# Last block of an eight-turn kernel: the experts' low-rank inner product in single passes of split activations, finished in the next turn

## Chip, cores and metric

One core of a Trainium2 chip runs the whole program. The metric is the device time of one execution in microseconds, as the median of several. Smaller is better.

## What is computed

The reference chains four layers over eight sequences of 512 tokens with 128 features: an attention without a score matrix, a feed-forward net with quantised operands, a causal softmax attention with 16 heads, and a mixture of eight experts. Only the last one matters here:

```python
t = nx.reshape(-1, Dq)                       # normalised tokens, D=128
probs = softmax(t @ gate_w.T)                # E=8 experts, the best K=2 are kept, weights renormalised
base1 = t @ w1.T ; base3 = t @ w3.T          # F=512
h1 = base1[None] + 2 * einsum('etr,efr->etf', einsum('td,erd->etr', t, a1), b1)     # R=16
h3 = base3[None] + 2 * einsum('etr,efr->etf', einsum('td,erd->etr', t, a3), b3)
act = silu(h1) * h3
out_e = einsum('etf,df->etd', act, w2) + 2 * einsum('etr,edr->etd', einsum('etf,erf->etr', act, a2), b2)
out = einsum('te,etd->td', weights, out_e)
```

The inner product `act · a2` is the one whose form is changed. It has 8 x 16 = 128 rows.

## The kernel before

The last block is the function `ffn1`. One turn handles one sequence, so there are eight turns, 0 to 7 (`in_pairs`: turn 0, a loop of three bodies of two turns, turn 7). All five engines run their own list of instructions in the order in which the code writes them, and meet only through semaphores. There is no scheduler: what stands earlier in an engine's function runs earlier, and a wait holds everything behind it on that engine.

A turn has eight steps n = 0 to 7. `STEPS` names for each step a quarter f of the 512 hidden features and a slot s, the first or second chosen expert of each token: (0,0), (1,0), (0,1), (1,1), (2,0), (3,0), (2,1), (3,1). In the text "act n", "silu n", "weight n" stand for what an engine does in step n:

- TensorE, `hidden`: twelve products of 512 columns in steps with s = 0, six in steps with s = 1. They are products of the type fp32r, each of one pass, in threes (`halves`, L1229 to L1231): high weights by low data, high by high, low by high. They fill the two banks of the quarter.
- ScalarE, L2127: the silu of the first bank into `sg`.
- VectorE, L2230: that times the second bank, into `acts`, which occupies `PRE_sb`.
- GpSimd, L2164: times the expert's weight `W`, in place; after a step with s = 1 it adds the two slots into `asum` (L2167).

Beside this, turn i prepares turn i + 1: TensorE transposes the next tokens (`turn_x`, after step 0), forms the gate's logits and the low-rank products `u` (after step 1), transposes the selection (after step 4) and spreads it to four masks (after steps 5 and 6). ScalarE and VectorE keep each of them: ScalarE `keep_logits`, `keep_u`, `keep_selection` and `keep_mask` (L2115, masks 0 and 1 after silu 5, masks 2 and 3 after silu 6). VectorE ranks the experts (`rank_experts`, ten short steps from L1288 on), keeps the low half of `u` (L2178), picks the two experts (`select`, eight short steps from L1304 on, between act 2 and act 3) and multiplies `u` by the masks into `umh` and `uml` (L2186 and L2191, three of the four after act 7). The next turn's first low-rank products on TensorE (those that read `qS` and `kS`) wait for all of them.

A turn ends with the inner product `down_low_rank` on TensorE: eight products of 512 columns of full fp32 (L2036 with `asum` for the first bank, L2039 with the second slot's `acts` for the second), into PSUM banks 2 and 3, which must be free of masks 2 and 3. VectorE's `mask_c` (two products with the masks, one sum; L2196, L2199) turns the two banks into `cm`. The product `down` (L2047, L2048) with `w2t` and `b2t` comes in the next turn after step 1, and VectorE adds it to the result (`add_out`, L2204), which SyncE stores.

Turn 0 is fuller: VectorE also normalises two groups of tokens (`apply`, four instructions at L116 each, after act 2 and after act 6), and GpSimd computes a normalisation factor in seven small operations ahead of weight 4.

Of the kernel before, what the change touches and what calls it, by code (L numbers as in the profile page):

```python
# [15 lines left out]
P = 128  # L16
# [1914 lines left out]
def ffn1(nc, g, out):  # L1931
# [9 lines left out]
    with ExitStack() as ctx:  # L1941
# [6 lines left out]
        sg = sb("sg_d", [P, 2, S])  # L1948
        acts = g.PRE[:, :].rearrange("p (s f n) -> p s f n", s=2, f=NF)
        asum = sb("asum", [P, NF, S])  # L1950
        cm, cd = sb("cm", [P, S]), sb("cd", [P, S])
        w3, b3 = ([sb(n + part, [P, F1], F32R) for part in "hl"] for n in ("w3", "b3"))
        split = [(g.w3t, w3), (g.b3t, b3)]
# [10 lines left out]
        const_high, const_low = sem("w3_high"), sem("w3_low")  # L1964
        MASK_BANKS = (1, 0, 2, 3)
# [19 lines left out]
        def _(pe):  # L1985
# [43 lines left out]
            def down_low_rank(i):  # L2029

                for f in range(NF):
                    pe.wait_ge(asum_ready, i * 4 + f + 1)
                    if f == 0 and not is_seq(i, LAST):

                        pe.wait_ge(m_kept, i * 4 + 7)
                    nc.tensor.matmul(PS[:, 2, :], g.a2t[:, f, :], asum[:, f, :], start=(f == 0), stop=(f == NF - 1))  # L2036
                    if f == 0 and not is_seq(i, LAST):
                        pe.wait_ge(m_kept, i * 4 + 8)
                    ins = nc.tensor.matmul(PS[:, 3, :], g.a2t[:, f, :], acts[:, 1, f, :], start=(f == 0), stop=(f == NF - 1))  # L2039
                ins.then_inc(c_ready, 1)  # L2040

            def down(i):
                pe.wait_ge(cm_ready, i + 1)
                for t in range(NT):
                    ts_ = slice(t * P, (t + 1) * P)
                    for f in range(NF):
                        nc.tensor.matmul(PS[:, 1, ts_], asum[:, f, ts_], g.w2t[:, f, :], start=(f == 0), stop=False)  # L2047
                    ins = nc.tensor.matmul(PS[:, 1, ts_], cm[:, ts_], g.b2t[:, :], start=False, stop=True)  # L2048
# [21 lines left out]
            def turn(i, slot):  # L2070
                first, last = is_seq(i, 0), is_seq(i, LAST)
                for n in range(8):
# [11 lines left out]
                    if n == 1:  # L2084
                        if not last:
                            ex.logits(pe, i + 1, 1 - slot)
                            low_rank(i + 1, 1 - slot)
                        if not first:
                            down(i - 1)
# [5 lines left out]
                down_low_rank(i)  # L2095

            pe.wait_ge(ex.const_low, len(ex.split))
            in_pairs(pe, turn)
            down(LAST)

        @block.scalar
        def _(act):
# [17 lines left out]

            def turn(i, slot):
                first, last = is_seq(i, 0), is_seq(i, LAST)
                for n, (f, s) in enumerate(STEPS):
# [6 lines left out]
                    if last:  # L2130
                        continue
                    if n == 0:
                        ex.keep_x(act, i + 1, 1 - slot)
                    elif n == 1:
                        ex.keep_logits(act, i + 1)
                        keep_u(i + 1)
                    elif n == 2:
                        ex.second_weight(act, i + 1)
                    elif n == 4:
# [5 lines left out]
            for whole, (high, low) in split:  # L2145
                nc.scalar.activation(high[:], whole[:], ACT.Copy).then_inc(const_high, 1)
# [6 lines left out]
        def _(pool):  # L2153
# [4 lines left out]

            def turn(i, slot):
                for n, (f, s) in enumerate(STEPS):  # L2160
# [12 lines left out]
        def _(dve):  # L2173
# [19 lines left out]
            def mask_c(i, slot):  # L2193
                dve.wait_ge(c_ready, i + 1)
                for dst, k, bank in ((cm, 0, 2), (cd, 1, 3)):
                    nc.vector.scalar_tensor_tensor(out=dst[:, :], in0=M[:, slot, k, :], scalar=2.0, in1=PS[:, bank, :],  # L2196
                                                   op0=ALU.mult, op1=ALU.mult).then_inc(cm_steps, 1)
                dve.wait_ge(cm_steps, i * 2 + 2)
# [26 lines left out]

            def turn(i, slot):
# [167 lines left out]
```

## Time and profile before

| | us |
|---|---|
| median of 3 runs | 998.54 (995.51 to 999.68) |
| the profiled execution | 999.71 |
| its span in the profile | 997.8 |
| turns 0 to 7 in that span | from about 711 to the end |

| engine | busy over the whole span | instructions |
|---|---|---|
| TensorE | 879.4 us, 88% | 6457 |
| VectorE | 751.7 us, 75% | 1499 |
| ScalarE | 524.2 us, 53% | 772 |
| GpSimd | 456.1 us, 46% | 601 |

The span is the time from the first to the last instruction that the hardware profiler saw on the core; the execution's own time is 1.9 us longer. The shares are means over stages with different limits, and the change lies in the last 290 us alone. In a timeline each line has a start in us from the span's start, a duration, the engine, the line of the kernel, what is written and read, and in brackets the idle time before it with what ended it.

### The profile page before, as it was taken

To read this page: it belongs to the slowest core of one execution; us is meant where nothing else is said; L and a number is where in the kernel's file an instruction comes from. 1 tells how busy PE (TensorE), PEld (TensorE's weight loads), DVE (VectorE), ACT (ScalarE), POOL (GpSimd) and SP (SyncE) were. 2 spreads that over 40 slices of the span, in tenths; PEclk is the share of its full clock that TensorE was granted. 3 is DMA by queue.
4 is the path that set the end of the run, shared out by engine and by line. 5 is a ranking of instruction groups with operands and counts; after the bars stand their busy time and mean duration, and the time that the engine had idled before them with its cause. 6 is when DMAs were issued, how large, how long until landed. Compare 5 with 4: busy or idle time off the path is not lost. (4 is left out here: it accounts for less than half of the span.)

```text
span 997.8 us, 18285 instructions
## 1 busy us (share of the span) xinstructions
PE 879.4 (88%) x6457; PEld 580.3 (58%) x6457; DVE 751.7 (75%) x1499; ACT 524.2 (53%) x772; POOL 456.1 (46%) x601
## 2 busy tenths in 40 slices
PE   5799999997777784689999999997979999999997
PEld 4677777783565553444444444443547767766775
DVE  4888889967899993878888888987676656656642
ACT  4577777896345354257776677767522223132210
POOL 4122222224566666226556656535563454355343
PEclk9899999999899999779999999999999999999999
DMA  9100000000000005554344434300000000000000
GB/s 284 59 11 11 11 11 11 11 1 0 5 1 11 1 11 117 130 128 100 90 98 111 97 81 98 79 4 13 12 0 22 1 22 21 21 0 21 11 11 11
DMA packets 35637, 43.33 MB, mean 43 GB/s; under 512 B 4825, under 2 KB 27769, under 8 KB 35569
## 3 DMA queue, kind: packets, MB, share of 16 engines
q1 hardware_dynamic: 35569, 42.43, 17.3%
q8 instruction: 42, 0.69, 0.3%
q14 instruction: 26, 0.21, 0.1%
HBM read 21.21 MB, written 15.07 MB: 36 GB/s over the span
## 5 line engine op out<-in xcount | busy, mean ns | idle before, releaser
L1709 ACT ACTIVATE PT<-PS 128x1024 f32<-128x1024 f32 x160 | 162.9, 1022 | 67.8 <-PE PS L1493 67.6
L1763 POOL TENSOR_SCALAR_AFFINE_SELECT PT<-PT 128x256 f32<-128x256 f32 (+1 forms) x224 | 97.6, 451 | 131.7 <-ACT PT L1709 129.7
L2164 POOL TENSOR_TENSOR PRE_sb<-PRE_sb,VA 128x512 f32<-128x512 f32 x64 | 82.4, 1289 | 140.2 <-DVE PRE_sb L2230 140.1
L2127 ACT ACTIVATE sg_d<-PS 128x512 f32<-128x512 f32 x64 | 38.3, 598 | 176.7 <-PE PS L1231 176.7
L2230 DVE TENSOR_TENSOR PRE_sb<-sg_d,PS 128x512 f32<-128x512 f32 x64 | 43.4, 686 | 79.2 <-ACT sg_d L2127 77.8
L426 ACT ACTIVATE E<-PS,m 128x512 f32<-128x512 f32 x128 | 85.7, 690 | 28.3 <-PE PS L314 19.6
L1478 PE MATMUL PS<-kS,qS 48*128 48x384 bf16 (+3 forms) x512 | 74.5, 315 | 24.0 <-DVE spread L1923 9.7
L1800 DVE TENSOR_REDUCE negm<-PS 128x2 f32<-128x1024 f32 x64 | 77.9, 1223 | 23.3 <-PE PS L1482 21.7
L1508 PE MATMUL PS<-PT,VA 128*32 128x512 f32 (+3 forms) x1024 | 89.3, 444 | 1.8 <-POOL PT L1763 1.7
L471 POOL TENSOR_SCALAR Qs<-Qs 128x1024 f32<-128x1024 f32 x32 | 34.3, 1071 | 106.9 <-ACT Qs L407 106.9
L1803 DVE TENSOR_REDUCE negm<-PS 128x2 f32<-128x768 f32 x64 | 61.1, 954 | 12.7 <-PE PS L1482 12.4
L1493 PE MATMUL PS<-qS,kS 51*128 51x384 bf16 (+3 forms) x512 | 63.7, 307 | 3.9 <-DVE negm L1804 1.8
L342 PE MATMUL PS<-Qs,AW 128*128 128x512 f32 x128 | 58.9, 605 | 5.2 <-DVE PRE_sb L596 5.2
L1493 PEld LDWEIGHTS PS<-qS,kS 51*128 51x128 bf16 x512 | 17.3, 94 | 77.0 <-issue 36.1
L329 PEld LDWEIGHTS PS<-xs_sb,KB 128*128 128x128 f32 x448 | 58.7, 191 | 4.7
L1482 PEld LDWEIGHTS PS<-halves 64*128 64x128 bf16 x1024 | 49.1, 99 | 20.3 <-issue 3.1
L329 PE MATMUL PS<-xs_sb,KB 128*128 128x128 f32 x448 | 59.0, 275 | 0.0
L1482 PE MATMUL PS<-halves 64*128 64x128 bf16 (+1 forms) x1024 | 58.8, 210 | 0.0
L604 DVE SCALAR_TENSOR_TENSOR KB<-E,PS 128x512 f32<-128x512 f32 x64 | 42.5, 685 | 17.8 <-ACT E L426 16.3
L402 ACT ACTIVATE Qs<-Qs,eps_c,ks 128x512 f32<-128x512 f32 x64 | 51.7, 814 | 2.5 <-DVE ks L540 2.5
L849 PE MATMUL PS<-low_space_sb,xT_sb 128*128 128x352 f32 x128 | 45.4, 502 | 8.5 <-DVE hh L1131 7.4
L1478 PEld LDWEIGHTS PS<-kS,qS 48*128 48x128 bf16 x512 | 25.6, 97 | 43.6 <-DVE negm L1800 13.9
(310 smaller groups left out, 2276.0 us busy)
## 6 DMA issues: line engine op xcount, KB each, us to landing
qk_rows<-parts SPq DMA_DIRECT2D x32, 192.0 KB, 2.8
qS<-qk_rows SPq DMA_DIRECT2D x32, 192.0 KB, 4.3
kS<-qk_rows SPq DMA_DIRECT2D x32, 192.0 KB, 4.5
xs_sb<-XN_sb SPq DMA_DIRECT2D x23, 256.0 KB, 2.3
qk_rows<-parts SPq DMA_DIRECT2D x32, 128.0 KB, 2.8
X_sb<-in_x_dram SPq DMA_DIRECT2D x8, 256.0 KB, 5.9
qk_rows<-parts SPq DMA_DIRECT2D x32, 64.0 KB, 2.5
out_dram<-X_sb SPq DMA_DIRECT2D x8, 256.0 KB, 2.3
```

Source lines behind the costliest of these rows:

```text
L329: ins = nc.tensor.matmul(PS[:, 4 + c // 4, (c % 4) * P:(c % 4 + 1) * P], KB[:, t, c * P:(c + 1) * P], x_rows(i)[:, t, :], start=(t == 0), ...
L342: ins = nc.tensor.matmul(PS[:, 6, :], AW[:, c, :], Qs[:, slot, c, :], start=(c == 0), stop=(c == NC0 - 1))
L426: nc.scalar.activation(E[:, u % RING, :], PS[:, RING_BANKS[u % RING], :], ACT.Exp, bias=m1[:, 0:1]).then_inc(e_ready, 1)
L1478: nc.tensor.matmul(bank[:, col:col + W], q[:, k * P:(k + 1) * P], key[:, 0:W], start=True, stop=False)
L1482: ins = nc.tensor.matmul(PS[:, 1 + 2 * ring_pair + j % 2, end - P + 64 * half:end], halves[rows, half, :], halves[rows, 2 + half, 64 * hal ...
L1493: ins = nc.tensor.matmul(PS[:, 1 + 2 * ring_pair + j % 2, col:col + W], key[:, kt * P:(kt + 1) * P], q[:, kt * P:S], start=True, stop=True)
L1508: ins = nc.tensor.matmul(PS[32 * j:32 * j + 32, 7, kt * P:S], VA[:, slot, kt, 4 * quad + j, :], PT[:, quad % 2, u, c:c + W], start=(kt == ...
L1709: nc.scalar.activation(PT[:, quad % 2, u, :], PS[:, b:b + 2, :].rearrange("p b n -> p (b n)"), ACT.Exp).then_inc(exp_ready, 1)
L1763: nc.gpsimd.affine_select(out=v, in_=v, pattern=[[0, 4 if u == 4 else 2], [1, P]], compare_op=ALU.is_ge, fill=0.0, base=0, channel_multipl ...
L1800: ins = nc.vector.tensor_reduce(negm[:, 3, :, 2 * quad + u], PS[:, b:b + 2, :], AX.X, ALU.max, negate=True)
L1803: nc.vector.tensor_reduce(negm[:, 2, :, pair], PS[:, b:b + 2, 0:384], AX.X, ALU.max, negate=True)
L2164: nc.gpsimd.tensor_tensor(acts[:, s, f, :], acts[:, s, f, :], W[:, slot, s, :], ALU.mult).then_inc(weighted, 1)
```

## The change

The inner product is formed from both slots' activations apart, each split into a high and a low half. ScalarE copies an activation to fp32r (`high_of`), GpSimd subtracts that from it (`low_of`), and TensorE forms for each quarter and slot high by `a2` high, high by `a2` low, low by `a2` high: 24 products of one pass where eight of full fp32 stood. Since the first bank now holds the first slot alone and not the sum, the second mask becomes the sum of the two (`whole_mask`, VectorE, once a turn). The product is cut in two: `c_begin` (16 products) at the turn's end, and `c_rest` (8) after step 0 of the next turn; `mask_c` moves there too, ahead of `keep_x_low`. `down` moves from step 1 to step 3 of the next turn, and `add_out` with it. `add_slots` puts the sums into the buffers of `w1t`, `b1t`, `w3t`, `b3t`, which are no longer needed, and waits for the `down` that read them last. `sg`, `cm` and `cd` move to free space in `VA`. Three new constants' halves (`a2h`, `a2l`) are made in turn 0.

```diff
+            def c_part(f, of_high, first=False, final=False):
+                for k in range(2):
+                    bank, a2h, a2l = PS[:, 2 + k, :], a2[0][:, f, :], a2[1][:, f, :]
+                    if of_high:
+                        nc.tensor.matmul(bank, a2h, high[k][:, f, :], start=first, stop=False, skip_group_check=True)
+                        ins = nc.tensor.matmul(bank, a2l, high[k][:, f, :], start=False, stop=False, skip_group_check=True)
+                    else:
+                        ins = nc.tensor.matmul(bank, a2h, low[k][:, f, :], start=False, stop=final, skip_group_check=True)
+                return ins
+
+            def c_begin(i):
+                if not is_seq(i, LAST):
+                    pe.wait_ge(m_kept, i * 4 + 8)
...
+                for f in range(2):
+                    pe.wait_ge(act_low, i * 8 + f + 3)
+                    c_part(f, True, first=(f == 0))
+                    c_part(f, False)
+                pe.wait_ge(act_high, i * 8 + 7)
+                c_part(2, True)
+
+            def c_rest(i):
+                pe.wait_ge(act_low, i * 8 + 7)
+                c_part(2, False)
+                pe.wait_ge(act_high, i * 8 + 8)
+                c_part(3, True)
+                pe.wait_ge(act_low, i * 8 + 8)
+                c_part(3, False, final=True).then_inc(c_ready, 1)
...
             def down(i):
-                pe.wait_ge(cm_ready, i + 1)
                 for t in range(NT):
...
+                        if t == 0:
+                            pe.wait_ge(asum_ready, i * 4 + f + 1)
...
+                    if n == 0 and not first:
+                        c_rest(i - 1)
...
+                    elif n == 3 and not first:
+                        down(i - 1)
...
-                down_low_rank(i)
+                c_begin(i)
...
+            def high_of(i, n):
+                f, s = STEPS[n]
...
+                act.wait_ge(weighted, i * 8 + n + 1)
+                nc.scalar.activation(high[s][:, f, :], acts[:, s, f, :], ACT.Copy).then_inc(act_high, 1)
...
                     elif n in (5, 6):
-                        keep_mask(i + 1, 1 - slot, 2 * n - 10)
-                        keep_mask(i + 1, 1 - slot, 2 * n - 9)
+                        if not last:
+                            keep_mask(i + 1, 1 - slot, 2 * n - 10)
+                            keep_mask(i + 1, 1 - slot, 2 * n - 9)
+                        high_of(i, n - 1)
+                    elif n == 7:
+                        high_of(i, 6)
+                        high_of(i, 7)
...
+            def low_of(i, n):
+                f, s = STEPS[n]
+                pool.wait_ge(act_high, i * 8 + n + 1)
+                nc.gpsimd.tensor_tensor(low[s][:, f, :], acts[:, s, f, :], high[s][:, f, :].bitcast(F32), ALU.subtract).then_inc(act_low, 1)
...
-                    if s == 1:
-                        pool.wait_ge(weighted, i * 8 + n + 1)
-                        nc.gpsimd.tensor_tensor(asum[:, f, :], acts[:, 0, f, :], acts[:, 1, f, :], ALU.add).then_inc(asum_ready, 1)
+                    if n in (1, 2, 5, 6):
+                        low_of(i, n - 1)
+                    elif n in (3, 7):
+                        low_of(i, n - 1)
+                        low_of(i, n)
+                        add_slots(i, n // 2 - 1)
+                        add_slots(i, n // 2)
...
+            def whole_mask(slot):
+                nc.vector.tensor_tensor(M[:, slot, 1, :], M[:, slot, 1, :], M[:, slot, 0, :], ALU.add).then_inc(cm_steps, 1)
```

Two places show how the order moves. The first is ScalarE in the second half of turn 0 (the loop's turns have the same order), from silu 5 to the turn's end. Before (L2127 is the silu, L2115 keeps masks 0 and 1 in `parts` and masks 2 and 3 in `VA`):

```order
L2127 ACTIVATE sg_d<-PS 128x512
L2115 ACTIVATE parts<-PS 128x512 x2
L2127 ACTIVATE sg_d<-PS 128x512
L2115 ACTIVATE VA<-PS 128x512 x2
L2127 ACTIVATE sg_d<-PS 128x512
```

Changed (the silu is L2161, the masks L2142, and L2153 is `high_of`):

```order
L2161 ACTIVATE VA<-PS 128x512
L2142 ACTIVATE parts<-PS 128x512 x2
L2153 ACTIVATE act_high<-PRE_sb 128x512
L2161 ACTIVATE VA<-PS 128x512
L2142 ACTIVATE VA<-PS 128x512 x2
L2153 ACTIVATE act_high<-PRE_sb 128x512
L2161 ACTIVATE VA<-PS 128x512
L2153 ACTIVATE act_high<-PRE_sb 128x512 x2
```

A copy of an activation's high half now stands between silu 5 with its masks and silu 6, and one between silu 6 with its masks and silu 7; the first of them is that of step 4.

The second place is GpSimd in the last turn, whole. Before (L2164 weights an activation, L2167 adds the slots):

```order
L2164 TENSOR_TENSOR PRE_sb<-PRE_sb,VA 128x512 x3
L2167 TENSOR_TENSOR asum<-PRE_sb 128x512
L2164 TENSOR_TENSOR PRE_sb<-PRE_sb,VA 128x512
L2167 TENSOR_TENSOR asum<-PRE_sb 128x512
L2164 TENSOR_TENSOR PRE_sb<-PRE_sb,VA 128x512 x3
```

Changed, from weight 3 to weight 6 (L2221 weights, L2209 is `low_of`, L2214 adds the slots):

```order
L2221 TENSOR_TENSOR PRE_sb<-PRE_sb,VA 128x512
L2209 TENSOR_TENSOR act_low<-PRE_sb,act_high 128x512 x2
L2214 TENSOR_TENSOR w1t_sb<-PRE_sb 128x512
L2214 TENSOR_TENSOR b1t_sb<-PRE_sb 128x512
L2221 TENSOR_TENSOR PRE_sb<-PRE_sb,VA 128x512 x2
L2209 TENSOR_TENSOR act_low<-PRE_sb,act_high 128x512
L2221 TENSOR_TENSOR PRE_sb<-PRE_sb,VA 128x512
```

Between weight 3 and weight 4 stood one operation, a sum. Now four stand there, two low halves and two sums. A turn has 20 operations of this size on GpSimd instead of 12.

## Rows read from the trace of the kernel before

**Rows 1.** The page's head.
```profile
span 997.8 us, 18285 instructions
```
**Rows 2.** Chain that ended last, two turns' ends: start, duration, what.
```profile
846.94 0.86 PE PS L2036 x2
...
881.43 0.86 PE PS L2036 x2
```
**Rows 3.** Timeline of TensorE, one middle turn.
```profile
853.88 0.39 PE L1230 MATMUL PS<-xTh_d,w1h 128*128 128x512 f32 x1
...
856.21 0.39 PE L1231 MATMUL PS<-qS,b3l 128*128 128x512 f32 x1
...
856.79 0.48 PE L1229 MATMUL PS<-xTl_d,w1h 128*128 128x512 f32 x1
...
860.92 0.47 PE L1229 MATMUL PS<-xTl_d,a1h 128*128 128x512 f32 x1
...
866.78 0.48 PE L1229 MATMUL PS<-kS,b1h 128*128 128x512 f32 x1
...
873.31 0.39 PE L1253 MATMUL PS<-identb,sel 128*22 128x128 bf16 x4 [0.42 <-DVEq L1315]
```
**Rows 4.** Timeline of VectorE, the same turn.
```profile
861.33 1.51 DVE L1288 TENSOR_TENSOR xT_sb<-lg 128x256 f32<-128x256 f32 x1
862.76 0.41 DVE L1289 TENSOR_TENSOR xT_sb<-lg 128x256 f32<-128x256 f32 x1
...
865.63 1.22 DVE L2178 SCALAR_TENSOR_TENSOR low_space_sb<-PS,low_space_sb 128x1024 f32<-128x1024 f32 x1
...
869.09 0.69 DVE L2230 TENSOR_TENSOR PRE_sb<-sg_d,PS 128x512 f32<-128x512 f32 x1 [1.21 <-ACT sg_d L2127]
...
873.36 1.28 DVE L2230 TENSOR_TENSOR PRE_sb<-sg_d,PS 128x512 f32<-128x512 f32 x2 [0.15 <-DVE sel L1313]
...
882.10 0.69 DVE L2230 TENSOR_TENSOR PRE_sb<-sg_d,PS 128x512 f32<-128x512 f32 x1 [1.45 <-ACT sg_d L2127]
...
884.97 1.21 DVE L2191 TENSOR_TENSOR kS<-low_space_sb,PS 128x1024 fp32r<-128x1024 f32 x1
```
**Rows 5.** Timeline of GpSimd, the same turn.
```profile
861.26 1.30 POOL L2164 TENSOR_TENSOR PRE_sb<-PRE_sb,VA 128x512 f32<-128x512 f32 x1 [1.86 <-DVE PRE_sb L2230]
...
869.85 1.29 POOL L2164 TENSOR_TENSOR PRE_sb<-PRE_sb,VA 128x512 f32<-128x512 f32 x1 [7.29 <-DVE PRE_sb L2230]
```
**Rows 6.** Line L1308 in turns 1 to 6: durations in ns, least/median/most.
```profile
L1308 DVE TENSOR_SCALAR wt<-gap_tanh x6: 154/1270/1270, 766.6 to 938.9; 128x4 f32<-128x4 f32 x6
```
**Rows 7.** Timeline of ScalarE, the same turn.
```profile
877.20 0.60 ACT L2127 ACTIVATE sg_d<-PS 128x512 f32<-128x512 f32 x1 [2.87 <-PE PS L1231]
877.70 1.08 ACT L2115 ACTIVATE parts<-PS 128x512 bf16<-128x512 f32 x2
```
**Rows 8.** Timeline of ScalarE, ahead of turn 0.
```profile
710.51 0.63 ACT L2146 ACTIVATE w3h<-w3t_sb 128x512 fp32r<-128x512 f32 x1 [2.89 <-PEq L1349]
```
**Rows 9.** Timeline of all engines, turn 0 and the start of turn 1.
```profile
732.44 1.28 DVE L2230 TENSOR_TENSOR PRE_sb<-sg_d,PS 128x512 f32<-128x512 f32 x2
...
735.93 0.20 POOL L124 TENSOR_SCALAR vare_sb<-mv_sb 128x4 f32<-128x4 f32 x1
...
739.53 3.76 POOL L2164 TENSOR_TENSOR PRE_sb<-PRE_sb,VA 128x512 f32<-128x512 f32 x3
...
741.26 3.71 DVE L116 TENSOR_SCALAR XN_sb<-X_sb,mv_sb,factor_sb 128x128 f32<-128x128 f32 x4
...
750.98 0.40 PE L1229 MATMUL PS<-kS,b1h 128*128 128x512 f32 x1
```
**Rows 10.** A half-microsecond window: length, TensorE busy, granted clock, DMA share, GB/s.
```profile
733.50:734.00 0.50, 0.50 (x2) 0.50 0.00 0
```
**Rows 11.** Timeline of TensorE, the end of turn 7 and what follows.
```profile
978.73 1.02 PE L2036 MATMUL PS<-asum,a2t_sb 128*128 128x512 f32 x2
...
987.99 1.16 PE L2047 MATMUL PS<-w2t_sb,asum 128*128 128x128 f32 x8 [2.10 <-DVE cm L2199]
```

More of the change, by code:

```diff
@@ L2027, in hidden @@
                 ins.then_inc(h_ready, 1)
[L2029 to L2040, printed above, removed]
+            def c_part(f, of_high, first=False, final=False):
[10 more added lines that the diff above has]
+                    pe.wait_ge(m_kept, i * 4 + 8)
+                if is_seq(i, 0):
+                    pe.wait_ge(const_low, 3)
+                for f in range(2):
[11 more added lines that the diff above has]
+                c_part(3, False, final=True).then_inc(c_ready, 1)
             def down(i):
-                pe.wait_ge(cm_ready, i + 1)
                 for t in range(NT):
@@ L2083, in turn @@
                         turn_on()
[L2084 to L2089, printed above, removed]
+                    if n == 1 and not last:
+                        ex.logits(pe, i + 1, 1 - slot)
+                        low_rank(i + 1, 1 - slot)
+                    elif n == 3 and not first:
+                        down(i - 1)
                     elif n == 4 and not last:
@@ L2119, in keep_on @@
                 nc.scalar.activation(onT[:, :], PS[:, 1, :], ACT.Copy).then_inc(onT_ready, 1)
+            def high_of(i, n):
+                f, s = STEPS[n]
+                if n == 2 and is_seq(i, 0):
+                    act.wait_ge(const_low, 2)
+                act.wait_ge(weighted, i * 8 + n + 1)
+                nc.scalar.activation(high[s][:, f, :], acts[:, s, f, :], ACT.Copy).then_inc(act_high, 1)
             def turn(i, slot):
@@ L2229, in turn @@
                     dve.wait_ge(silu_ready, i * 8 + n + 1)
+                    if not first:
+                        dve.wait_ge(asum_ready, i * 4 - 3 + f)
                     nc.vector.tensor_tensor(acts[:, s, f, :], sg[:, n % 2, :], PS[:, 5 + 2 * (f % 2), :], ALU.mult).then_inc(act_ready, 1)
@@ L2237, in turn @@
                         apply(LAST)
-                    if n == 0 and not last:
-                        ex.keep_x_low(dve, i + 1, 1 - slot)
-                    elif n == 1:
-                        if not last:
-                            ex.rank_experts(dve, i + 1)
-                            keep_u_low(i + 1)
-                        if not first:
+                    if n == 0:
+                        if first:
+                            whole_mask(0)
+                        else:
+                            mask_c(i - 1, 1 - slot)
+                        if not last:
+                            ex.keep_x_low(dve, i + 1, 1 - slot)
+                    elif n == 1 and not last:
+                        ex.rank_experts(dve, i + 1)
+                        keep_u_low(i + 1)
+                    elif n == 3:
+                        if first:
+                            split_low(2)
+                        else:
                             add_out(i - 1)
@@ L2253, in turn, with split_low @@
                         mask_u_low(i + 1, 1 - slot, 1)
-                mask_c(i, slot)
-            for n, (whole, (high, low)) in enumerate(split):
+                        whole_mask(1 - slot)
+            def split_low(n):
+                whole, (whole_high, whole_low) = split[n]
                 dve.wait_ge(const_high, n + 1)
-                nc.vector.tensor_tensor(low[:], whole[:], high[:].bitcast(F32), ALU.subtract).then_inc(const_low, 1)
+                nc.vector.tensor_tensor(whole_low[:], whole[:], whole_high[:].bitcast(F32), ALU.subtract).then_inc(const_low, 1)
+            split_low(0)
+            split_low(1)
             in_pairs(dve, turn)
+            mask_c(LAST, LAST % 2)
             add_out(LAST)
```

50 lines of the change are left out of this document (35 added, 15 removed).

## The prediction

> **What bounds the kernel now.** I read the page first (its 88% for TensorE is a mean and decides nothing), then the chain of waits, then the timeline of one middle turn engine by engine. In the chain the same product at a turn's end returns after 34.49 us (881.43 less 846.94), and nearly everything between is TensorE's [rows 2]. The timeline agrees: the only wait of some size on TensorE in that turn is 0.42 us for the selection [rows 3]. So a middle turn is TensorE's work. The other engines follow with slack. The question is what slack is left when GpSimd and ScalarE get work that TensorE then waits for.
>
> **What TensorE saves.** Removed are eight products of full fp32 a turn, 0.86 us each, two records in the profile [rows 2]: 6.88. Added are 24 products of one pass. Their price is the step from one fp32r product to the next: (856.21 - 853.88) / 10 = 0.233 us [rows 3], so 5.59. TensorE saves 1.29 us a turn. `down` moves past steps 2 and 3 at the same price; there it covers the waits for act 2 and for the selection. TensorE's own work would then allow a turn of 34.49 - 6.88 + 5.59 - 0.42 = 32.8 us.
>
> **What GpSimd gets.** Back to back its operations of 128x512 follow each other by (3.76 - 1.28) / 2 = 1.24 us, and one takes 1.28 [rows 9]. Twenty are 25 us a turn, under 34. Its share is not the problem, its order is. Weight 4 stands behind low 2, low 3, add 0 and add 1, all behind weight 3, which needs act 3. The copy high 4 needs weight 4, and on ScalarE silu 6 and the keeping of masks 2 and 3 stand behind high 4. `c_begin` on TensorE waits for those masks. Act 3 in turn stands behind ranking and selection, which start from the logits. That closes a ring from one turn's logits to the next turn's.
>
> **The ring, step by step**, from the end of the logits (the next product starts at 860.92 [rows 3]) as time 0:
> - The ranking starts at 0.41 and act 2 can start when the low half of `u` is kept: 865.63 + 1.14 - 860.92 = 5.85 [rows 3, 4]; 1.14 is that instruction's 1.22 less the 0.08 by which followers overlap.
> - In it lies a hold. The first ranking step took 1.51 us, its twin 0.41 [rows 4]; it began 0.07 after weight 1 began on GpSimd and ended 0.28 after that ended [rows 4, 5]. Hold: 1.10. With the change low 0 follows weight 1 at once. I add a second hold of 1.10 (bounds 0 and 1.28, one GpSimd operation; I take the measured one). 6.95.
> - Act 2 to act 3: 873.36 - 869.09 = 4.27 [rows 4], kept, since low 1 takes the place of add 0 beside it. 11.22.
> - Act 3 to weight 3: 869.85 - 869.09 = 0.76 [rows 4, 5]. Weight 4 starts five operations later, 6.20, and ends after 1.28. 19.46.
> - High 4: a copy of that form took 0.63 [rows 8]; I estimate 0.05 for the hand-over, as in the 0.07 after acts. Silu 6 at 20.1.
> - Masks 2 and 3 kept: 877.70 + 1.08 - 877.20 = 1.58 [rows 7]. `c_begin` starts at 21.7 and takes 16 x 0.233 = 3.7: 25.4. The first three products of the next step 0: 26.2.
> - Beside it: silu 6, two masks, high 5 and silu 7 are 1.5 + 0.6, act 7 another 0.63, then act 7 and the four instructions at the end of which `uml` is whole, 884.97 + 1.21 - 882.10 = 4.08 [rows 4]: 26.9. TensorE waits for that, to 26.95.
> - Nine products (2.10), `c_rest` (8 x 0.233 = 1.86), transposes (856.79 - 856.44 = 0.35, 856.44 being one step after 856.21), step 1 with the logits (860.92 - 856.79 = 4.13) [rows 3]: 35.4.
>
> So the ring is 35.4 us where TensorE alone needs 32.8. The turn gets 0.9 us **longer**, and TensorE stands idle 1.9 us before `c_begin` and 0.7 in step 0.
>
> A rule of the Trainium skill (SBUF — State Buffer, section "Who interferes with whom") says that a VectorE instruction with two inputs in SBUF contends with a GpSimd instruction that reads SBUF, and that the one that starts second blocks until the first ends. By that rule low 0 holds one ranking step as weight 1 does, and the sum is as it stands; if the held step of 1.51 us were something else that low 0 doesn't repeat, the ring would be 34.3.
>
> **Turn 0.** Act 3 was at 732.44 [rows 9]; the second hold makes it 733.54. The subtraction for `a2l` follows at once and reads two tiles as the held step did; it is as large as an act (0.69), so I let weight 3 wait for its end, 734.83. Four operations on, add 1 starts at 739.79 and ends at 741.07. The factor chain is 739.53 - 735.93 = 3.60 [rows 9], so weight 4 runs from 744.67 to 745.95 and silu 6 starts at 746.63. Act 6 is at 747.26; 0.60 later `apply` takes its 3.71 [rows 9]; act 7 is at 751.57 and `uml` whole at 755.65. TensorE goes on at 755.70, against 750.98 before [rows 9]: **+4.7**. The copy for `a2h` and `whole_mask` lie in idle time of their engines (VectorE has 5 us at a turn's end, after 884.97 + 1.21, before act 0) and cost nothing; without that cover each would cost about 0.7.
>
> **The sum.** +4.7 in turn 0. `c_rest` ahead of turn 1's logits: +1.9. Five rings between the logits of turns 1 and 6, 5 x 0.9: +4.5. From those of turn 6 to the low-rank products of turn 7: before, 34.49 less what lies from 854.35 (two steps after 853.88) to 860.92 [rows 2, 3], 27.92; now 26.95: -1.0. `c_rest` in turn 7: +1.9. `mask_c` now stands ahead of `keep_x_low`, which the logits wait for; 0.2 + 2.1 + 0.75 of it fit the 3.2 us of transposes and step 1, but only just.
>
> The end: before, 997.8 - 978.73 = 19.07 from the last hidden product [rows 1, 11]. Now GpSimd runs weight 5, low 4, weight 6, low 5, weight 7, low 6 and low 7 after act 5. The last ends 0.2 + 0.63 + 0.76 + 6 x 1.24 + 1.28 = 10.3 after step 5, which is 7.3 after step 7 (twelve products, 3.0). Two products, 0.5; hand-over 0.2; `mask_c` 2.1, as the 2.10 of idle time before `down` [rows 11]; then 9.81 as before less the first four products of `down`, 0.9, which now run before: 19.0. Change -0.1.
>
> Total: 4.7 + 1.9 + 4.5 - 1.0 + 1.9 - 0.1 = +11.9 against the profiled execution's 999.71, so 1011.6. The median shown is 1.2 below that execution; the forecast for the median is **1010**. Half a per cent, 5 us, is about what a measurement of this kernel can tell from no change.
>
> **The rivals.**
> A. *The ring and the clock.* After its stall in turn 0 TensorE was granted half speed, 1.2 of 2.4 GHz [rows 10], for about 3.5 us of work, so some 1.75 us were lost. It also happened in `down` after 2.10 us idle, not in the middle turns, where waits are under half a microsecond. The ring has 2.6 us of idle time a turn. If the clock falls in each of six turns and the wait for `uml` takes back 0.7 of 1.75, that adds 6 us; without it 10: 1016 to 1020. Against it: the two stalls are apart. Chance 0.14.
> B. *Low 0 holds nothing* (it comes between steps that don't need what it takes): ring 34.3, seven times 1.1 less: 1002, no change that can be told. Chance 0.13.
> C. *The other side: VectorE's short steps start first and GpSimd gives way.* Then the 1.10 of the ranking goes, and the 1.12 of a selection step (1270 against 154 ns [rows 6]) as well. The ring is 32.1, under TensorE's 32.8. Faster by 5 us needs a ring under about 33, turn 0 gaining too. Turn 0 keeps about +1, as `apply` loses two such holds; five turns are -8.5, the way to turn 7's low-rank products -3.5, `c_rest` twice +3.8: about -7, and 991. Its mechanism is a sentence in the same section of the Trainium skill: issue order, not the kind of operation, decides who blocks. Against it: the holds in the trace fell on VectorE. Chance 0.08.
> D. *The change isn't what it says*: the order of instructions shows that it is. No chance of its own.
> The ring as written keeps 0.62. A remainder of 0.03 is for more holds than I count, slower still.
>
> **The numbers.** The forecast is the likeliest case, 1010; with GpSimd at 1.22 to 1.28 us an operation and the hand-overs twice or half, it spans 1003 to 1017. The range of 998 to 1021 takes in B and A and leaves out C and the remainder. Slower by over 0.5% (above 1003.5): 0.62 of the ring, A and the remainder, less a little, 0.77. Same: B and that little, 0.14. Faster: C and a bit of luck, 0.09.
>
> **What the profile would show.** Right: TensorE idle before `c_begin`, released by ScalarE's mask, about 1.9 us in each middle turn; turn ends 35 to 36 us apart; weight 4 back to back behind add 1; high 4 and silu 6 right behind weight 4; the selection's wait of 0.42 gone; two held ranking steps. Products of 0.23 us where 0.86 stood. Wrong: turn ends 33 us apart, or no wait before `c_begin`; A, if the granted clock falls in middle turns; B, if one ranking step alone is held.

## The result and the profile after

| | before | after |
|---|---|---|
| median, us | 999.11 (995.51 to 1005.88) | 1011.12 (1009.66 to 1015.92) |
| span of the profiled execution | 997.8 | 1007.6 |

The ratio is 1.0135, with a 95% interval of 1.0105 to 1.0165: **slower by 1.35%**. By the medians of the four executions of each it is 12.0 us, 1.2%. One execution each of e1_adds_last (4016.87 us) and of e6_low_mask_early (2854.56 us) lies far outside the rest: the ranges and ratios below leave it out, the medians 1004.32 and 995.82 hold it and would be 1004.07 and 993.98 without it. The page's head of after, the answer to [rows 1], with TensorE's own line:

```profile
span 1007.6 us, 18631 instructions
...
PE 874.9 (87%) x6521; PEld 595.4 (59%) x6521; DVE 770.6 (76%) x1508; ACT 559.8 (56%) x837; POOL 537.2 (53%) x665
```

TensorE is busy 4.5 us less than before (874.9 against 879.4) and the program takes longer: the amount of TensorE's work no longer set the time. The waits of TensorE from 750 us to the end (us in total, times, longest) say for what it stands:

```profile
PE PS L2037 <- ACT VA L2142: 13.6, 6, 2.4
PE PS L1229 <- DVE kS L2252: 3.1, 4, 1.3
PE PS L2040 <- POOL act_low L2209: 1.8, 1, 1.8
PE PS L2070 <- POOL b3t_sb L2214: 0.7, 1, 0.7
```

The first line is `c_begin`, released by ScalarE's keeping of masks 2 and 3, in turns 1 to 6. The second is the low half of the masked operand, in the next step 0. Both were named ahead. TensorE's timeline of one middle turn, which answers to [rows 3]:

```profile
867.58 0.17 PE L1238 MATMUL PS<-gwh,xTl_d 128*128 128x8 f32 x1
...
890.32 0.50 PE L2037 MATMUL PS<-act_high,a2h 128*128 128x512 f32 x1 [2.20 <-ACT VA L2142]
...
895.53 0.47 PE L1229 MATMUL PS<-kS,b1h 128*128 128x512 f32 x1 [0.57 <-DVE kS L2252]
```

Follow the ring back from there. VectorE after the logits, as in [rows 4]:

```profile
869.24 0.42 DVE L1288 TENSOR_TENSOR xT_sb<-lg 128x256 f32<-128x256 f32 x1
869.58 1.52 DVE L1289 TENSOR_TENSOR xT_sb<-lg 128x256 f32<-128x256 f32 x1
871.13 1.39 DVE L1290 TENSOR_TENSOR xT_sb<-xT_sb,before_sb 128x256 f32<-128x256 f32 x1
872.55 0.42 DVE L1291 TENSOR_TENSOR xT_sb<-xT_sb 128x256 f32<-128x256 f32 x1
...
875.66 0.68 DVE L2297 TENSOR_TENSOR PRE_sb<-VA,PS 128x512 f32<-128x512 f32 x1
...
879.86 0.69 DVE L2297 TENSOR_TENSOR PRE_sb<-VA,PS 128x512 f32<-128x512 f32 x1 [0.23 <-DVE sel L1313]
```

Two ranking steps are held instead of one. GpSimd, as in [rows 5]:

```profile
869.26 1.55 POOL L2221 TENSOR_TENSOR PRE_sb<-PRE_sb,VA 128x512 f32<-128x512 f32 x1 [3.68 <-DVE PRE_sb L2297]
870.77 1.46 POOL L2209 TENSOR_TENSOR act_low<-PRE_sb,act_high 128x512 fp32r<-128x512 f32 x1
...
880.63 1.29 POOL L2221 TENSOR_TENSOR PRE_sb<-PRE_sb,VA 128x512 f32<-128x512 f32 x1 [1.70 <-DVE PRE_sb L2297]
881.88 2.53 POOL L2209 TENSOR_TENSOR act_low<-PRE_sb,act_high 128x512 fp32r<-128x512 f32 x2
884.37 1.29 POOL L2214 TENSOR_TENSOR w1t_sb<-PRE_sb 128x512 f32<-128x512 f32 x1
885.62 1.27 POOL L2214 TENSOR_TENSOR b1t_sb<-PRE_sb 128x512 f32<-128x512 f32 x1
886.86 2.50 POOL L2221 TENSOR_TENSOR PRE_sb<-PRE_sb,VA 128x512 f32<-128x512 f32 x2
```

From weight 3 (880.63) GpSimd goes on without a gap through low 2, low 3, add 0 and add 1 to weight 4, the first of the last two. ScalarE, as in [rows 7], waits for that with high 4, then has silu 6 and the masks:

```profile
888.18 0.63 ACT L2153 ACTIVATE act_high<-PRE_sb 128x512 fp32r<-128x512 f32 x1 [2.71 <-POOL PRE_sb L2221]
888.71 0.58 ACT L2161 ACTIVATE VA<-PS 128x512 f32<-128x512 f32 x1
889.19 1.08 ACT L2142 ACTIVATE VA<-PS 128x512 f32<-128x512 f32 x2
```

The masks end at 890.27, `c_begin` starts at 890.32. The forecast's own clock starts at the end of the logits, 867.58 + 1.25 = 868.83 (1.25 is 860.92 less the logits' first start of before, 859.67). On it:

| us after the logits | forecast | measured |
|---|---|---|
| act 2 | 6.95 | 6.83 |
| act 3 | 11.22 | 11.03 |
| end of weight 4 | 19.46 | 19.3 |
| `c_begin` | 21.7 | 21.49 |
| products that need `uml` | 26.95 | 26.70 |
| next logits' end | 35.4 | 35.20 |

The table leaves out the clock. The first logits product starts at 760.29, 796.19, 832.26, 867.58, 902.78 and 938.93, so the five rings are 35.90, 36.07, 35.32, 35.20 and 36.15. The granted clock of the four microseconds behind each `c_begin` (length, TensorE, its weight loads, VectorE, ScalarE, GpSimd, then clock, DMA share, GB/s):

```profile
782.50:786.50 4.00, 3.41 (x9) 2.69 (x10) 2.71 (x4) 2.17 (x5) 4.00 (x4) 0.57 0.00 0
820.00:824.00 4.00, 4.00 (x12) 3.11 (x11) 4.00 (x5) 1.26 (x2) 4.00 (x4) 0.57 0.01 2
855.50:859.50 4.00, 4.00 (x19) 3.14 (x17) 3.40 (x4) 1.52 (x4) 4.00 (x4) 1.00 0.00 0
890.50:894.50 4.00, 4.00 (x18) 3.29 (x19) 3.20 (x4) 1.52 (x4) 4.00 (x5) 1.00 0.00 0
926.00:930.00 4.00, 4.00 (x12) 3.12 (x11) 3.34 (x4) 1.54 (x4) 4.00 (x4) 0.57 0.00 0
```

A value between 0.5 and 1.00 is a mean over a stretch that holds both levels, 1.2 and 2.4 GHz. In these three turns TensorE is granted 1.2 GHz for a part of the time behind the stall, and they are the rings of 35.90 to 36.15. Behind the `c_begin` of turn 6 (961.69) the clock stayed at 1.00.

### The profile page after: what moved, and what is told of

Its sections match the earlier page's. It is cut to its first block and busy times, and to the rows that moved or that the text cites. A ratio compares the mean times of both kernels' runs of the same rounds, so it can differ in the third digit from the quotient of the medians.

```text
span 1007.6 us, 18631 instructions
## 1 busy us (share of the span) xinstructions
PE 874.9 (87%) x6521; PEld 595.4 (59%) x6521; DVE 770.6 (76%) x1508; ACT 559.8 (56%) x837; POOL 537.2 (53%) x665
## 5 line engine op out<-in xcount | busy, mean ns | idle before, releaser
L2221 POOL TENSOR_TENSOR PRE_sb<-PRE_sb,VA 128x512 f32<-128x512 f32 x64 | 84.0, 1317 | 79.1 <-DVE PRE_sb L2297 79.1
L2297 DVE TENSOR_TENSOR PRE_sb<-VA,PS 128x512 f32<-128x512 f32 x64 | 43.9, 686 | 88.4 <-ACT VA L2161 86.6
L2153 ACT ACTIVATE act_high<-PRE_sb 128x512 fp32r<-128x512 f32 x64 | 40.4, 631 | 94.1 <-POOL PRE_sb L2221 94.1
L2209 POOL TENSOR_TENSOR act_low<-PRE_sb,act_high 128x512 fp32r<-128x512 f32 x64 | 83.7, 1318 | 0.0
L2161 ACT ACTIVATE VA<-PS 128x512 f32<-128x512 f32 x64 | 38.0, 594 | 52.9 <-PE PS L1231 52.6
```

Of the source, the lines that this page charges most:

```text
L2209: nc.gpsimd.tensor_tensor(low[s][:, f, :], acts[:, s, f, :], high[s][:, f, :].bitcast(F32), ALU.subtract).then_inc(act_low, 1)
L2221: nc.gpsimd.tensor_tensor(acts[:, s, f, :], acts[:, s, f, :], W[:, slot, s, :], ALU.mult).then_inc(weighted, 1)
```

## The experiments

Twelve kernels were run, each beside the kernel before. "Ring" is the distance of the first logits products of neighbouring turns.

### Taking the change apart

**e1_adds_last.** All four sums behind low 7, so that weight 4 follows low 3:

```diff
-                        add_slots(i, n // 2 - 1)
-                        add_slots(i, n // 2)
+                        if n == 7:
+                            for k in range(NF):
+                                add_slots(i, k)
```

> The changed kernel with the four sums of the slots (add 0 to add 3) all behind low 7, so that weight 4 follows low 3 at once. The same work on every engine, in another order on GpSimd. Theory R (the ring logits, ranking, act 3, weight 3, GpSimd's queue, weight 4, high 4, silu 6, masks, c_begin): weight 4 comes 2 x 1.25 = 2.5 us earlier, the ring falls from 35.2 to 32.7, and TensorE's own 32.8 to 33.3 bounds the turn; six turns and turn 0 give 12 to 16 us back: 995 to 999 us, level with the kernel before or a little under it. TensorE's wait for masks ahead of c_begin all but gone. Theory T (the loss lies in what TensorE does itself: c_rest ahead of the logits, down behind step 3): no change, 1011 us, turn ends 35.2 us apart.

Measured: 1004.32 us (998.57 to 1006.89), ratio 1.004 (1.0017 to 1.0063). The rings are 33.13 to 33.29, as the theory has it (32.8 to 33.3), and the waits at `c_begin` in the middle turns, 13.6 us in all, are gone. What TensorE waits for now is:

```profile
PE PS L1229 <- DVE kS L2253: 6.0, 7, 2.8
PE PS L1238 <- DVE xTl_d L1277: 2.0, 6, 0.6
PE PS L2040 <- POOL act_low L2209: 1.8, 1, 1.8
PE PS L2070 <- POOL w3t_sb L2214: 1.2, 1, 1.2
```

So the two sums ahead of weight 4, 1.25 us each, held the ring: without them it is 2.1 us shorter than the change's undisturbed 35.26, and then the low masks and the low half of x end the waits. The median is above the 995 to 999 expected; the executions spread over 8 us and the profiled one was the fastest (998.57, mean granted clock 0.965). The four slowest (1005.99 to 1006.89) had a mean clock of 0.957 to 0.961; no trace of one was taken, so where they lost their time is not shown.

**e2_before_down3**, the down product alone, in the kernel before. `down` and `add_out` in step 3 there (with two halves of `asum`), no split:

```diff
-                        if not first:
-                            down(i - 1)
+                    elif n == 3 and not first:
+                        down(i - 1, 1 - slot)
```

> The kernel before with one part of the change alone: down and add_out in step 3 of the next turn instead of step 1 (asum is doubled, since it is still read when the next turn's sums are written). Theory R: down covers the waits of 0.42 and 0.39 us for the selection and act 3, nothing of the ring is in this kernel, so six turns get about 0.8 us shorter: 994 to 996 us, turn ends about 33.7 us apart. Theory T: the later place costs, 999 us or more.

Measured: 991.28 us (988.90 to 993.58), ratio **0.9902** (0.9875 to 0.993). Every ring is 33.29 where it was 34.42 to 34.51, and TensorE waits for nothing between 757 and 925 us. In the same stretch of the kernel before it waited for two things in each of five turns, for the selection [rows 3] and for act 3:

```profile
PE PS L1229 <- DVE PRE_sb L2230: 2.2, 5, 0.5
PE PS L1253 <- DVEq L1315: 1.7, 5, 0.4
```

The gain a turn is 1.2 us, not the 0.8 expected: the two waits, 3.9 us in five turns or 0.8 a turn, went, and another 0.4 that no row of waits showed. This is the fastest kernel of the study. The change contains this gain and loses it: with it the split costs 1011.12 - 991.28 = 19.8 us by the medians, which come from different rounds, and 2.3% or some 23 us by the ratios 1.0135 and 0.9902.

**e7_down_step1**, the change without it. `down` and `add_out` back in step 1, all else as changed:

```diff
-                    elif n == 3 and not first:
+                    if n == 1 and not first:
                         down(i - 1)
```

> The change with its down product and output sums back in step 1, everything else as changed. Ring: act 2 then waits for silu 2, whose product stands behind the down product on TensorE, and not for the selection; by the gain of 1.2 us a turn that moving it alone brought to the kernel before, a turn is 36 to 37 us instead of 35.7 and the time 1015 to 1019. Rival (the ring sets the turn and the down product moves only within TensorE's idle time): act 2's start hardly moves, a turn stays 35.7, 1010 to 1012.

Measured: 1027.58 us (1025.32 to 1028.07), ratio 1.0288 (1.026 to 1.0316). That is 9 us beyond the top of the expectation. The direction was right (act 2 waits), the size was not. VectorE in a middle turn, whose logits start at 875.68:

```profile
883.76 0.68 DVE L2266 TENSOR_TENSOR X_sb<-X_sb,PS 128x512 f32 x1
885.11 0.69 DVE L2297 TENSOR_TENSOR PRE_sb<-VA,PS 128x512 f32<-128x512 f32 x1 [0.67 <-ACT VA L2161]
```

Act 2 starts 9.43 us after the first logits product, against 875.66 - 867.58 = 8.08 in the change: 1.35 more, since silu 2 stands behind the down product. Besides, the granted clock fell behind `c_begin` in every turn here, so the rings are 37.41 to 37.84 (35.73 on average in the change): 9.2 us over five. From turn 6's `c_begin` to the end it is 1025.7 - 974.84 = 50.86 us against 1007.6 - 961.69 = 45.91: another 4.95, which the expectation had left out. Turn 7 has no ranking that act 2 could wait for, so there the down product alone stands ahead of GpSimd's last operations. By the medians, moving the down product is worth 16.5 us in the changed kernel and 8.3 us in the one before: the two parts of the change are not a sum.

### The links of the ring

**e3_low0_short.** Low 0 works on 8 of its 512 columns and leaves out the rest of that part of the inner product. The rest is filled with zeros once, ahead of the turns:

```diff
+                part = slice(0, 8) if n == 0 else slice(0, S)
-                nc.gpsimd.tensor_tensor(low[s][:, f, :], acts[:, s, f, :], ...
+                nc.gpsimd.tensor_tensor(low[s][:, f, part], acts[:, s, f, part], ...
```

> The changed kernel with low 0 on 8 columns instead of 512 (it leaves out the rest of the low half of step 0's activation). Theory R: GpSimd holds one ranking step and not two, 1.0 to 1.1 us less of the ring in each of six turns and in turn 0: 1003 to 1005 us, turn ends about 34.1 us apart, one ranking step of 1.5 us instead of two. If the second hold is not on the ring (another path is as long), or if low 0 isn't what holds it: 1010 to 1011 us.

Measured: 1003.22 us (1002.15 to 1008.79), ratio 1.0032 (1.0013 to 1.0052); the rings are 34.14 to 34.46. The profiled execution was the slowest of the twelve (1008.79 us), and its excess lies at the start: it reached the seventh product of turn 0 at 717.12, the change's at 710.26, and from there to the end it took 289.6 us against 297.3. One ranking step is held and the next is free:

```profile
836.60 1.28 DVE L1288 TENSOR_TENSOR xT_sb<-lg 128x256 f32<-128x256 f32 x1 [0.37 <-ACT lg L1268]
837.80 0.42 DVE L1289 TENSOR_TENSOR xT_sb<-lg 128x256 f32<-128x256 f32 x1
838.26 0.43 DVE L1290 TENSOR_TENSOR xT_sb<-xT_sb,before_sb 128x256 f32<-128x256 f32 x1
```

The hold by low 0 is real and is on the ring. This is rival B made true by hand, and its ring (34.3) and time (1002) are near those that rival B had.

**e4_high4_later.** High 4 stands behind the masks instead of ahead of silu 6:

```diff
-                        high_of(i, n - 1)
+                        if n == 6:
+                            high_of(i, 4)
+                            high_of(i, 5)
```

> The changed kernel with the copy high 4 behind silu 6 and masks 2 and 3 on ScalarE, next to high 5; GpSimd's order is kept. Theory R: silu 6 and the masks no longer wait for weight 4, so c_begin isn't held; its last part then waits for high 6, which GpSimd's queue still sets (weight 4, weight 5, low 4, weight 6): part of the 2.3 us comes back, I estimate 0.8 to 1.0 us a turn: 1003 to 1006 us. TensorE's wait moves from the first product of c_begin to its third quarter. Theory T: no change, 1011 us.

Measured: 1007.67 us (1006.05 to 1012.08), ratio 1.0077 (1.0048 to 1.0107). That is 3.5 us less than the change where 5 to 8 were expected. The wait moved to high 6, as expected, but stayed longer. TensorE's waits from 750 us:

```profile
PE PS L2037 <- ACT act_high L2153: 9.2, 6, 1.8
PE PS L1229 <- DVE kS L2254: 2.2, 5, 1.0
```

`c_begin` needs high 6, and that needs weight 6, which stands behind weight 4, weight 5 and low 4. The masks were the last link but not the only one.

### What is left once the ring is cut

**e5_factor.** As the first experiment, with turn 0's `factor(LAST)` ahead of weight 3:

```diff
-                    if is_seq(i, 0) and n == 4:
+                    if is_seq(i, 0) and n == 3:
                         factor(LAST)
```

> The four sums behind low 7, as in the first experiment, and the factor chain of turn 0 ahead of weight 3 instead of ahead of weight 4. Ring: in turn 0 the 3.6 us of the factor chain then lie beside the wait for act 3 (VectorE's selection), where GpSimd had 2 to 3 us idle, instead of between weight 3 and weight 4; turn 0 ends about 2 us earlier and nothing else changes: about 2 us under the first experiment, 1001 to 1003. Rival (turn 0's length is set by VectorE's `apply` or by ScalarE, the chain of GpSimd is covered): no change, 1003 to 1005.

Measured: 1001.94 us (997.95 to 1006.38), ratio 1.0045 (1.0028 to 1.0062). From the seventh product of turn 0 (`w3h`) to turn 1's logits it is 46.91 us instead of 48.37, 1.46 less. The two ratios overlap, so the profile shows the gain and the medians alone do not.

**e6_low_mask_early.** In addition `mask_u_low` for slot 0 after act 6 instead of after act 7:

```diff
-                    elif n == 7 and not last:
+                    elif n == 6 and not last:
                         mask_u_low(i + 1, 1 - slot, 0)
+                    elif n == 7 and not last:
```

> As e5_factor, and the low half of the first masked operand is computed after act 6 instead of after act 7, so that the last VectorE instruction ahead of the next turn is done one instruction earlier. TensorE waited 0.55 to 0.85 us for the low halves in step 0 of each turn. Ring: if that wait is on the path that sets the turn's length, a turn is 32.6 instead of 33.2, 3 to 4 us less than e5_factor. Rival (the wait is for the sum of the instructions, not for their order, or low 7 ahead of c_rest takes its place): within 1 us of e5_factor.

Measured: 995.82 us (990.96 to 1002.23), ratio 0.997 (0.9945 to 0.9995). Three rings are 32.10, 32.29 and 32.43, so TensorE alone needs less than the 32.8 of the forecast; two are 35.59 and 35.14. VectorE ahead of the first of the long ones, and GpSimd beside it:

```profile
847.28 8.00 DVE L2290 TENSOR_TENSOR parts<-parts 128x512 bf16<-128x512 bf16 x1
```

```profile
846.18 1.34 POOL L2221 TENSOR_TENSOR PRE_sb<-PRE_sb,VA 128x512 f32<-128x512 f32 x1
847.44 2.58 POOL L2209 TENSOR_TENSOR act_low<-PRE_sb,act_high 128x512 fp32r<-128x512 f32 x2
...
853.66 1.33 POOL L2214 TENSOR_TENSOR b3t_sb<-PRE_sb 128x512 f32<-128x512 f32 x1
```

The whole mask's addition, 0.42 to 0.5 us long when free, took 8.00: from inside weight 7 until just after GpSimd's last sum (853.66 + 1.33 = 854.99), over six operations that follow each other without a gap. TensorE then waited 3.38 us for the low half of x (the first long ring), and its clock was granted at half from 858.5 to 865.5 (the second). Six executions lie between 990.96 and 993.98 and five between 997.67 and 1002.23; the profiled one (998.41) is of the second group. That the first group had no such hold fits, but no trace of one was taken.

This is the fastest kernel with the split, and still slower than e2_before_down3 (0.9902) without it. The two profiled executions, 8.1 us apart from the seventh product of turn 0 on, show where: up to turn 1's logits the split takes 3.1 us more (47.34 against 44.21), from turn 6's logits to the end 3.9 more (70.4 against 66.5), and the five rings together only 1.1 more (167.55 against 166.45), the two held ones included.

**e8_before_low_mask_early**, the same in the kernel before: `down` in step 3 and the low mask after act 6, no split:

> The kernel before with its down product in step 3 and the low mask after act 6 instead of act 7; no split of the activations. That kernel's middle turns showed no wait on TensorE, so the theory that it is bound by TensorE's work expects no change against e2_before_down3: ratio 0.990, within 0.002. Rival (VectorE's order still delays the masked operands): 1 to 3 us less, 0.988 or lower.

Measured: 993.73 us (991.65 to 994.88), ratio 0.9952 (0.9935 to 0.9969), slower than without the move by half a per cent and outside the expected 0.990 within 0.002. The rings are the same 33.28 to 33.30, so the middle turns are bound by TensorE as the theory says. The loss is turn 0's: there the low mask stands between `apply` and act 7, and the inner product at the turn's end waits 2.28 us for a sum (0.64 without the move).

**e9_whole_mask.** As e6_low_mask_early, with that addition behind `keep_x_low` in step 0, when GpSimd is idle:

```diff
+                        whole_mask(slot)
...
                         mask_u_low(i + 1, 1 - slot, 1)
-                        whole_mask(1 - slot)
```

> As e6_low_mask_early, with the bf16 addition that makes the whole mask moved from the end of the turn before (where GpSimd works without a gap) to behind the low half of x in step 0, where GpSimd and VectorE both wait. In e6's profile that addition took 8.00 us in one turn, until GpSimd's last sum had ended, and TensorE waited 3.4 us for x; in the other turns it took 0.4 to 1.5 us. Theory (GpSimd's unbroken run of operations holds that addition now and then): no turn of over 33 us any more, five rings near 32.3, and a median some 2 to 4 us under e6's, 992 to 994, with a smaller spread. Rival (the hold passes to whatever two-input step stands in its place, or it was one stray): turns of 35 us remain and the median is within 1 us of e6's.

Measured: 1005.99 us (1002.59 to 1007.49), ratio 1.0079 (1.006 to 1.0099): ten to twelve microseconds worse than e6_low_mask_early. Neither number held (992 to 994, or within 1 us of that kernel); the rival's mechanism did, that the hold passes to the step that stands in its place. The rings are 34.29 to 36.08. The addition itself took 0.41 to 0.83, and 1.51 once, in turn 7. But the sum `cm + cd` in `mask_c`, 0.69 long in the change, now meets the same run of GpSimd:

```profile
857.27 3.10 DVE L2262 TENSOR_TENSOR VA<-VA 128x512 f32<-128x512 f32 x1
860.29 0.74 DVE L1277 SCALAR_TENSOR_TENSOR xTl_d<-PS,norm_w_sb,xTh_d 128x512 fp32r<-128x512 f32 x1
```

```profile
856.03 1.30 POOL L2214 TENSOR_TENSOR w3t_sb<-PRE_sb 128x512 f32<-128x512 f32 x1
857.29 1.31 POOL L2214 TENSOR_TENSOR b3t_sb<-PRE_sb 128x512 f32<-128x512 f32 x1
858.54 1.28 POOL L2221 TENSOR_TENSOR PRE_sb<-PRE_sb,VA 128x512 f32<-128x512 f32 x1
```

It ends 0.55 after GpSimd's weight 0 (859.82), and the low half of x stands behind it. In a turn of e6_low_mask_early (821.15) the same step took 1.04 and GpSimd's sum beside it 1.74 instead of 1.3: there VectorE got in at the boundary. Every middle turn now pays, TensorE waiting 6.9 us in five turns for x.

**e10_after_whole_mask**, the same move in the change alone.

> The change with the same move of the whole mask's addition alone. In the changed kernel's profile it took 4.3 us in two of seven turns and 0.6 in the others, but VectorE has 5 us of idle time there. Theory (covered, as predicted): within 1.5 us of the change, 1009 to 1012. Rival (the hold costs something in turns that the profiled execution does not show): 2 us less or more than that.

Measured: 1010.73 us (1010.24 to 1011.25), ratio 1.0131 (1.0112 to 1.015), against 1.0135. In the change's profile the addition took 4.30 and 4.35 us in two of its turns (930.66 and 966.68) and 0.56 to 1.25 otherwise; behind `keep_x_low` it took 0.41 to 0.58 in each of eight. Its release brings nothing measurable. In the change the first of the two ends at 934.96 and act 0 (934.88) stands 0.15 behind its silu, as it stands 0.13 behind it in a turn without a hold; the second delays act 0 to 970.95, 1.07 behind its silu, in turn 7, where no next logits wait.

**e11_mask_then_apply** and **e12_last_sums**, one on top of the other, both on e9_whole_mask. The low mask ahead of `apply`:

```diff
                     elif n == 6 and not last:
                         mask_u_low(i + 1, 1 - slot, 0)
+                        if first:
+                            apply(LAST)
```

> As e9_whole_mask, and in turn 0 the low mask stands ahead of `apply` (3.6 us) instead of behind it. TensorE waited 2.8 us in turn 1's step 0 for that low mask. Theory: it then waits for the second slot's masks, which come 1.2 us later than before, so about 1 to 1.5 us is gained. Rival (TensorE's wait only moves one step on, as act 7 is 1.2 us later): no change or 1 us more than e9.

Measured: 1005.95 us (1003.63 to 1007.89), ratio 1.0083 (1.0064 to 1.0102). Against the 1.0079 of e9_whole_mask nothing shows. The last turn's first two sums early:

```diff
+                        if is_seq(i, LAST):
+                            add_slots(i, n // 2 - 1)
+                            add_slots(i, n // 2)
-                        if n == 7:
+                        elif n == 7:
```

> As e11_mask_then_apply, and in the last turn alone GpSimd's first two sums go back behind low 3, where no mask is waited for. In e6's profile TensorE waited 1.8 us for low 7 and 2.7 us for the four sums in the last `down`. Theory: two of the sums' waits go and low 7 moves by no more than what GpSimd's gap before weight 4 doesn't hold: 1 to 2 us less than e11. Rival (GpSimd has no gap in the last turn, so low 7 comes 2.5 us later and the waits only change their names): within 0.5 us of e11.

Measured: 1002.64 us (1000.80 to 1007.19), ratio 1.0051 (1.0031 to 1.007). By the medians 3.3 less than e11_mask_then_apply, but the intervals touch and the two spans are 1003.1 and 1002.3; whether the last sums gave it stays open.

## Why the prediction was right, and where its terms missed

The forecast was 1010 and the median is 1011.12, by the mechanism that was named. The terms do not all hold, though; the sum came right partly because two misses cancel. Both profiled executions are compared from the seventh product of turn 0, the first with `w3h` (712.52 before, 710.26 after; TensorE runs the same products ahead of it in both, and the 2.26 us between them are taken as no part of the change). The end is counted from the first product of turn 7's inner product.

| term | forecast | measured | from |
|---|---|---|---|
| turn 0 | +4.7 | +4.29 | 753.01 - 710.26 against 750.98 - 712.52 |
| `c_rest` ahead of turn 1's logits | +1.9 | +1.95 | 7.28 against 5.33 |
| five rings | +4.5 | +6.35 | 178.64 against 172.29 |
| to turn 7's low-rank products | -1.0 | -1.05 | 27.98 against 29.03 |
| `c_rest` in turn 7 | +1.9 | +1.93 | 23.03 against 21.10 |
| the end | -0.1 | -1.41 | 17.66 against 19.07 |
| sum | +11.9 | +12.06 | |

- **The ring** was right at each of its points to 0.25 us in a turn whose clock stayed whole. The experiments hold three of its links: the sums ahead of weight 4 (cut: 33.2), low 0's hold (cut: 34.3), and high 4 ahead of the masks (moved: 3.5 us where 5 to 8 were expected).
- **The two held ranking steps** came as forecast, and rival B is refuted in the profile (1.52 and 1.39) and by its own kernel. The Trainium skill (SBUF — State Buffer, section "Who interferes with whom") has the instruction that issues second block until the first ends; here VectorE's step that started 0.32 after weight 1 ended 0.29 after it, so the trace agrees in kind, but weight 1 itself also took 1.55 instead of 1.29. The 8.00 us of e6_low_mask_early, over six operations, go beyond that sentence, and there the measurement decides.
- **The clock** is what the five rings' term lacked. It was priced at zero in the likeliest case, and rival A had it in each of six turns. It fell in three of six middle turns, at about 0.8 a turn (36.04 on average less 35.26): 2.3 us. Without it the term is +4.0, where +4.5 was forecast. Rival A, at 1 us a turn in six turns, was thus true in part.
- **The end** was mis-sized the other way: the clock that fell in `down` before (0.52 from 989.5 to 993.0) was granted in full in the changed kernel's `down` (1.00 from 997.5 to 1001.5). The forecast kept that loss on both sides; its absence cancels most of the rings' miss.
- **Turn 0**: weight 3 was said to wait for the end of `a2l`'s subtraction. It did not wait; it started 0.16 after the subtraction had started, and took longer:

```profile
731.13 0.69 DVE L2297 TENSOR_TENSOR PRE_sb<-VA,PS 128x512 f32<-128x512 f32 x1
731.74 0.68 DVE L2333 TENSOR_TENSOR a2l<-a2t_sb,a2h 128x512 fp32r<-128x512 f32 x1
```

```profile
731.90 1.66 POOL L2221 TENSOR_TENSOR PRE_sb<-PRE_sb,VA 128x512 f32<-128x512 f32 x1 [4.97 <-DVE PRE_sb L2297]
```

  Weight 3 ends 2.43 after act 3 starts; the forecast had 2.57. The price was right and its shape was not: the delay is inside the instruction's own duration.
- **Costed at nothing**: `whole_mask` costs nothing, as e10_after_whole_mask shows. No run takes the copy for `a2h` out; in the trace it took 0.62 us (713.41) and ScalarE was idle for 1.59 us behind it. But the cover of `whole_mask` was thinner than the forecast knew: the addition can take 4.3 us of the 5.0 it was given, and 8.0 where the sums stand last.
- **Rival C** (GpSimd gives way) is refuted for the ranking, where no hold went away.
- What the forecast did not separate is that the **down product's move** is a gain of its own, 0.98%. It named one wait on TensorE of some size, 0.42; the same turn has a second one, which the move covers too:

```profile
874.10 0.50 PE L1229 MATMUL PS<-xTl_d,w1h 128*128 128x512 f32 x1 [0.39 <-DVE PRE_sb L2230]
```

  So 32.8 us for TensorE's own work was too high: e6_low_mask_early has rings of 32.10 to 32.43. This moved no term of the sum, since the ring was longer. The whole loss, and this gain with it, is the split's.

## What to carry to other kernels

Fewer passes on the busiest engine pay only while the engines that prepare its operands keep ahead: write down the loop that runs from one turn's first result through every queue back to it, and compare its length with the busy engine's work before you add operations to any of its members. Place independent work (here the four sums) behind what the loop needs, but not so that GpSimd runs without a gap beside two-input VectorE steps on which TensorE waits. Run the parts of a change apart, since here one part alone was the fastest kernel of all.

## What the hardware showed that was not expected

- **A run of GpSimd operations without a gap can hold a VectorE step over several of them.** The same bf16 addition took 0.42, 1.58, 4.30 and 8.00 us, each of the three longer ones ending 0.3 us after the end of one of GpSimd's operations, the 4.30 and the 8.00 after the last before a gap; the f32 step `cm + cd` took 0.69, 1.04, 3.10 and 3.33. That GpSimd's run is the cause is read from these ends, and from e10_after_whole_mask, where the addition stands beside no such run and takes at most 0.58; GpSimd was not stopped in any run to test it. Which of the two gets in at a boundary differed between turns of one execution with the same order of work. The kernels e6_low_mask_early and e9_whole_mask show where it costs, e10_after_whole_mask where it costs nothing; what decides a boundary was not found.
- **When VectorE gets in, GpSimd's operation becomes longer** (1.66, 1.74 and 1.55 instead of 1.3), so in these traces a hold is seen as duration on either engine and not as idle time.
- **The granted clock does not follow the length of the wait alone.** At or behind the waits of 2.26, 2.26 and 2.35 us it fell to 1.2 GHz (783.09, 819.00 and 925.68), behind 2.31, 2.20 and 2.21 it stayed at 2.4 (855.11, 890.32 and 961.69). What tells the two apart was not found; turns with the same order of instructions differ by some 0.8 us through it.
